# A layer-norm, Gaussian-attention and feed-forward layer on 8 cores: 1/deviation refined on GpSimd, kernel rows on ScalarE, six slots, a later b2

### Which function is being tuned?

```python
xn  = layernorm(x)                          # x: (4, 4096, 1024), eps 1e-5
v   = xn @ input_weights.T                  # 8 heads of 128
p   = inv_norm * exp(-0.5 * ((k - q - off) / std)**2)   # fixed Gaussian rows, std 1, 2, 4, 8
att = einsum('hqk,bhkd->bhqd', p, v)        # only a band matters
h   = relu(xn @ w1 + b1)                    # w1: (1024, 4096)
out = x + att @ output_weight.T + h @ w2 + b2
```

### What was edited?

- From tile 5 on, the Newton step (with the addition of eps) is done by GpSimd in five small operations with a semaphore between dependent ones; VectorE keeps statistics and normalisation. ScalarE's Ln takes the variance with eps as a bias, and does its Ln and Exp for tiles 10 to 16 one tile earlier in its order.
- The scale by the sign and the normalisation factor of the Gaussian rows move from GpSimd into ScalarE's Square and Exp.
- Six slots for the normalised tiles instead of four.
- b2 is loaded by SyncE after the output weight has landed, instead of after x tile 9, and the DMA transposes wait for it no more. It is added by GpSimd behind the projection's residual add; the first feed-forward sum waits for it.
- The first load of w1 waits no more for the output weight to have landed.

```diff
--- before.py
+++ after.py
@@ -47,6 +47,9 @@
           (0, 768, 256), (1, 768, 256), (2, 768, 256), (3, 768, 256)]
 
 XT = 9
+
+NP = 5
+NSLOT = 6
 VORDER += [(t, gq * 512, 512) for t in range(4, NT) for gq in range(2)]
 
@@ -90,11 +93,9 @@
     att = at("att", 8 * OWN, BF16, ATT_AT)
     wout_sb = at("wout_sb", 8192, BF16, WOUT_AT)
 
-    xntm = [at(f"xntm{i}", 1024, BF16, ATT_AT + i * 2048) for i in range(4)]
+    xntm = [at(f"xntm{i}", 1024, BF16, ATT_AT + (0, 2048, 4096, 6144, 28672, 30720)[i]) for i in range(NSLOT)]
     g0 = at("g0", GW, F32, ATT_AT + 8192)
-    gs = at("gs", GW, F32, ATT_AT + 8192 + 1536)
     psq = [at(f"psq{k}", PCOL[k], F32, ATT_AT + 12288 + k * 1536) for k in range(4)]
-    pex = [at(f"pex{k}", PCOL[k], F32, ATT_AT + 18432 + k * 1536) for k in range(4)]
     xh = at("xh", 1024, F32, ATT_AT + 24576)
 
     w1p = [at(f"w1p{i}", 8 * PW, BF16, (WIN_AT, V_AT + 16384)[i]) for i in range(2)]
@@ -144,15 +147,14 @@
             sync.dma_start(xin(0)[:, :], xp[0:128, :]).then_inc(s_x[0], 16)
             sync.wait_ge(s_x[6], 16)
             sync.dma_start(small_sb[:, :], small[:, :]).then_inc(s_small, 16)
-            sync.wait_ge(s_x[9], 16)
-            sync.dma_start(b2_sb[:, :], b2t[:, :]).then_inc(s_b2, 16)
             sync.wait_ge(s_x[NT - 1], 16)
-            sync.wait_ge(s_b2, 16)
             for t in range(XT, NT):
                 sync.wait_ge(s_xn, t + 1)
                 sync.dma_start_transpose(
                     xn.rearrange("p (c n) -> p c n", c=8)[:, :, t * 128:(t + 1) * 128],
-                    xntm[t % 4][:, :]).then_inc(s_xd[t - XT], 16)
+                    xntm[t % NSLOT][:, :]).then_inc(s_xd[t - XT], 16)
+            sync.wait_ge(s_wout, 16)
+            sync.dma_start(b2_sb[:, :], b2t[:, :]).then_inc(s_b2, 16)
 
             for g2 in range(32 * (NPIECE - 1), NF2):
                 o, col, n = out_group(g2)
@@ -187,14 +189,25 @@
 
             g.iota(g0[:, :], pattern=[[-1, GW]], base=REACH[3], channel_multiplier=1,
                    allow_small_or_imprecise_dtypes=True).then_inc(s_iota, 1)
-            g.wait_ge(s_iota, 1)
-            g.wait_ge(s_small, 16)
-            g.tensor_scalar(gs[:, :], g0[:, :], small_sb[:, 32:33], None, op0=ALU.mult).then_inc(s_g, 1)
-            for k in range(4):
-                inv = float(np.float32(1.0 / (STD[k] * math.sqrt(2.0 * math.pi))))
-                g.wait_ge(s_pexp, k + 1)
-                g.tensor_scalar(prob[:, POFF[k]:POFF[k] + PCOL[k]], pex[k][:, :], inv, None,
-                                op0=ALU.mult).then_inc(s_prob, 1)
+
+            def root(t):
+
+                r, q, ve1 = rs[:, t:t + 1], nw[:, t:t + 1], ve[:, t:t + 1]
+                g.wait_ge(s_r0, t + 1)
+
+                done = 4 * (t - NP)
+                g.tensor_scalar(ve1, mv[:, 2 * t + 1:2 * t + 2], float(np.float32(EPS)), None,
+                                op0=ALU.add).then_inc(s_step, 1)
+                g.tensor_tensor(q, r, r, op=ALU.mult).then_inc(s_step, 1)
+                g.wait_ge(s_step, done + 2)
+                g.tensor_tensor(q, q, ve1, op=ALU.mult).then_inc(s_step, 1)
+                g.wait_ge(s_step, done + 3)
+                g.tensor_scalar(q, q, -0.5, 1.5, op0=ALU.mult, op1=ALU.add).then_inc(s_step, 1)
+                g.wait_ge(s_step, done + 4)
+                g.tensor_tensor(r, r, q, op=ALU.mult).then_inc(s_root, 1)
+
+            for t in range(NP, NT):
+                root(t)
             g.wait_ge(s_xd[NT - 1 - XT], 16)
             g.dma_start(wout_sb.rearrange("p (c n) -> p c n", c=8),
                         woutt.rearrange("(c p) n -> p c n", p=128)).then_inc(s_wout, 16)
@@ -212,16 +225,15 @@
                 ).then_inc(s_w2[p % 2], 16)
 
             g.wait_ge(s_vmm, len(VORDER))
-
-            g.wait_ge(s_wout, 16)
             load_w1(0)
-            g.wait_ge(s_b2, 16)
-            for o in range(NO):
-                g.wait_ge(s_xn, o + 1)
-                g.tensor_tensor(acc[o][:, :], acc[o][:, :], b2_sb[:, :], op=ALU.add).then_inc(s_xb, 1)
             g.wait_ge(s_amm, 32)
             load_w2(0)
             load_w1(1)
+
+            g.wait_ge(s_b2, 16)
+            for o in range(NO):
+                g.wait_ge(s_y, 2 * (o + 1))
+                g.tensor_tensor(acc[o][:, :], acc[o][:, :], b2_sb[:, :], op=ALU.add).then_inc(s_xb, 1)
             g.wait_ge(s_omm, 32)
             load_w2(1)
             for p in range(2, NPIECE):
@@ -386,6 +398,9 @@
                 v.bn_stats(st6[t % 2][:, 0:6], xin(t)[:, 0:512])
                 v.bn_stats(st6[t % 2][:, 6:12], xin(t)[:, 512:1024])
                 v.drain()
+                if t >= NP:
+                    v.bn_aggr(mv[:, 2 * t:2 * t + 2], st6[t % 2][:, :]).then_inc(s_var, 1)
+                    return
                 v.bn_aggr(mv[:, 2 * t:2 * t + 2], st6[t % 2][:, :])
                 v.drain()
                 v.tensor_scalar(ve[:, t:t + 1], mv[:, 2 * t + 1:2 * t + 2], float(np.float32(EPS)),
@@ -393,18 +408,21 @@
 
             def normalise(t):
                 r, q = rs[:, t:t + 1], nw[:, t:t + 1]
-                v.wait_ge(s_r0, t + 1)
-                v.scalar_tensor_tensor(q, r, ve[:, t:t + 1], r, op0=ALU.mult, op1=ALU.mult)
-                v.drain()
-                v.tensor_scalar(q, q, -0.5, 1.5, op0=ALU.mult, op1=ALU.add)
-                v.drain()
-                v.tensor_mul(r, r, q)
-                v.drain()
-                if 4 <= t < XT + 4:
-                    v.wait_ge(s_xt, t - 3)
-                elif t >= XT + 4:
-                    v.wait_ge(s_xd[t - 4 - XT], 16)
-                v.tensor_scalar(xntm[t % 4][:, :], xin(t)[:, :], mv[:, 2 * t:2 * t + 1], r,
+                if t >= NP:
+                    v.wait_ge(s_root, t - NP + 1)
+                else:
+                    v.wait_ge(s_r0, t + 1)
+                    v.scalar_tensor_tensor(q, r, ve[:, t:t + 1], r, op0=ALU.mult, op1=ALU.mult)
+                    v.drain()
+                    v.tensor_scalar(q, q, -0.5, 1.5, op0=ALU.mult, op1=ALU.add)
+                    v.drain()
+                    v.tensor_mul(r, r, q)
+                    v.drain()
+                if NSLOT <= t < XT + NSLOT:
+                    v.wait_ge(s_xt, t - NSLOT + 1)
+                elif t >= XT + NSLOT:
+                    v.wait_ge(s_xd[t - NSLOT - XT], 16)
+                v.tensor_scalar(xntm[t % NSLOT][:, :], xin(t)[:, :], mv[:, 2 * t:2 * t + 1], r,
                                 op0=ALU.subtract, op1=ALU.mult).then_inc(s_xn, 1)
 
             def att_odd(c):
@@ -418,10 +436,11 @@
                     o, gq = divmod(og, 2)
                     dst = acc[o][:, gq * 512:(gq + 1) * 512]
                     v.wait_ge(s_omm, og + 1)
-                    if gq == 0:
-                        v.wait_ge(s_xb, o + 1)
                     v.tensor_tensor(dst, pb[og % 4][:, :], dst, op=ALU.add).then_inc(s_y, 1)
 
+            v.memset(eps_sb[:, :], float(np.float32(EPS)))
+            for k in range(4):
+                v.memset(lninv[:, k:k + 1], -math.log(STD[k] * math.sqrt(2.0 * math.pi)))
             v.memset(one_sb[:, :], 1.0).then_inc(s_one, 1)
             v.wait_ge(s_i0, 1)
             v.tensor_scalar(id_sb[:, :], i0[:, :], 0.0, None, op0=ALU.is_equal).then_inc(s_id, 1)
@@ -445,6 +464,8 @@
             for g2 in range(NF2):
                 o, col, n = out_group(g2)
                 dst = acc[o][:, col:col + n]
+                if g2 < 32 and col == 0:
+                    v.wait_ge(s_xb, o + 1)
                 v.wait_ge(s_f2, g2 + 1)
                 v.tensor_tensor(dst, pb[g2 % 4][:, 0:n], dst, op=ALU.add).then_inc(s_fin, 1)
 
@@ -453,7 +474,10 @@
             def rstd(t):
                 r = rs[:, t:t + 1]
                 sc.wait_ge(s_var, t + 1)
-                sc.activation(r, ve[:, t:t + 1], AF.Ln)
+                if t >= NP:
+                    sc.activation(r, mv[:, 2 * t + 1:2 * t + 2], AF.Ln, bias=eps_sb[:, 0:1])
+                else:
+                    sc.activation(r, ve[:, t:t + 1], AF.Ln)
                 sc.drain()
                 sc.activation(r, r, AF.Exp, scale=-0.5).then_inc(s_r0, 1)
 
@@ -468,13 +492,16 @@
                 sc.copy(vt[:, t * 1024 + col:t * 1024 + col + n], pb[i % 4][:, 0:n]).then_inc(s_vev, 1)
 
             def kernel_row(k):
+
                 lo = REACH[3] - REACH[k]
                 if k == 0:
-                    sc.wait_ge(s_g, 1)
-                sc.activation(psq[k][:, :], gs[:, lo:lo + PCOL[k]], AF.Square,
-                              bias=one_sb[:, 0:1], scale=1.0 / STD[k])
+                    sc.wait_ge(s_iota, 1)
+                    sc.wait_ge(s_small, 16)
+                sc.activation(psq[k][:, :], g0[:, lo:lo + PCOL[k]], AF.Square,
+                              bias=one_sb[:, 0:1], scale=small_sb[:, 32 + k:33 + k])
                 sc.drain()
-                sc.activation(pex[k][:, :], psq[k][:, :], AF.Exp, scale=-0.5).then_inc(s_pexp, 1)
```

(23 more changed lines are left out.)

### What does the profiler show before the change?

One profiled execution on the slowest core, in us unless ns is written; L12 is line 12 of the kernel. 1 busy time (PEld: TensorE's weight loads), 2 busy tenths in 40 slices (PEclk: granted clock), 3 DMA queues, 4 the chain that ended last, 5 costly groups with the idle time before them and its releaser, 6 DMA issues.

```text
span 600.0 us, 7814 instructions; the slowest of 8 cores (594.4 to 600.0 us)
## 1 busy us (share of the span) xinstructions
PE 586.5 (98%) x3012; PEld 285.5 (48%) x3012; DVE 171.1 (29%) x315; ACT 136.8 (23%) x239; POOL 62.3 (10%) x56
## 2 busy tenths in 40 slices
PE   6998997999999999999999999999999999999998
PEld 6854473544444444444444444444444444444444
DVE  4687542543102030302122120303031211213033
ACT  2664650100240303031211213030302122120300
POOL 8000206990000000000000000000000000000000
PEclk9999998999999999999999999999999999999999
DMA  8994586409960000801700052080000000212034
GB/s 173 255 321 91 77 105 104 74 1 145 158 118 0 1 0 1 140 1 21 121 1 1 0 88 53 1 138 3 0 1 1 0 2 0 81 62 105 36 123 158
DMA packets 26420, 41.42 MB, mean 69 GB/s; under 512 B 9616, under 2 KB 9872, under 8 KB 26384
## 3 DMA queue, kind: packets, MB, share of 16 engines
q0 software_dynamic: 12752, 29.36, 26.9%
q1 hardware_dynamic: 13632, 11.55, 6.6%
HBM read 51.40 MB, written 8.39 MB: 100 GB/s over the span
## 4 chain that ended last, share of the span: by engine, by line
PE 86%; DMA 10%; POOL 2%; issue 0%; DVE 0%; ACTq 0%; ACT 0%; DVEq 0%; SPq 0%; POOLq 0%
PE pb L332 37%; PE pb L313 37%; PE pb L294 10%; DMA xh<-xp 6%; DMA wout_sb<-woutt 3%; PE pb L256 3%; POOL acc L168 1%; DMA xn<-xntm 1%; PE pb L276 1%; POOL win_sb L171 0%; DVE xntm L407 0%; ACTq L457 0%; DVE acc L449 0%; POOL i L177 0%; DVE nw L397 0%
## 5 line engine op out<-in xcount | busy, mean ns | idle before, releaser
L332 PE MATMUL pb<-w2p,hid 128*128 128x512 bf16 (+1 forms) x1032 | 223.5, 377 | 0.0
L313 PE MATMUL pb<-xn,w1p 128*128 128x512 bf16 x1024 | 223.5, 379 | 0.0
L449 DVE TENSOR_TENSOR acc<-pb,acc 128x512 f32<-128x512 f32 x129 | 88.7, 687 | 353.1 <-PE pb L332 353.1
L529 ACT ACTIVATE hid<-pb,small_sb 128x512 bf16<-128x512 f32 x128 | 87.9, 687 | 368.7 <-PE pb L313 368.7
L332 PEld LDWEIGHTS pb<-w2p,hid 128*128 128x128 bf16 x1032 | 101.1, 98 | 120.1
L313 PEld LDWEIGHTS pb<-xn,w1p 128*128 128x128 bf16 x1024 | 100.0, 98 | 121.0
L256 PE MATMUL pb<-win_sb,xn 128*128 128x512 bf16 (+1 forms) x336 | 60.8, 338 | 2.7 <-DMA xn<-xntm 1.8
L294 PE MATMUL pb<-wout_sb,att 128*128 128x512 bf16 x256 | 57.3, 387 | 3.3 <-DMA wout_sb<-woutt 3.3
L256 PEld LDWEIGHTS pb<-win_sb,xn 128*128 128x128 bf16 x336 | 32.3, 98 | 28.0 <-issue 3.6
L294 PEld LDWEIGHTS pb<-wout_sb,att 128*128 128x128 bf16 x256 | 25.4, 99 | 34.5 <-issue 5.8
L221 POOL TENSOR_TENSOR acc<-acc,b_sb 128x1024 f32<-128x1024 f32 x16 | 37.0, 2343 | 0.0
(11 more groups left out here) (33 smaller groups left out, 89.3 us busy)
## 6 DMA issues: line engine op xcount, KB each, us to landing
w1p<-w POOLq DMA_DIRECT2D x4, 2048.0 KB, 17.7
w2p<-w POOLq DMA_DIRECT2D x4, 2048.0 KB, 18.1
out<-acc SPq DMA_DIRECT2D x31, 256.0 KB, 2.0
acc<-xp POOLq DMA_DIRECT2D x15, 512.0 KB, 24.5
win_sb<-wint POOLq DMA_DIRECT2D x4, 512.0 KB, 14.8
wout_sb<-woutt POOLq DMA_DIRECT2D x1, 2048.0 KB, 19.0
acc<-xp SPq DMA_DIRECT2D x1, 512.0 KB, 4.2
xh<-xp POOLq DMA_DIRECT2D x1, 512.0 KB, 34.6
```

The costliest lines, as they stand in the source:

```text
L313: mm = pe.matmul(pb[4 + g1 % 4][:, :], w1p[p % 2][:, col:col + 128], xn[:, dc * TOK + c * 512:dc * TOK + (c + 1) * 512], start=(dc == 0), ...
L332: mm = pe.matmul(pb[g2 % 4][:, 0:n], hid[i % 2][:, b * 512 + tt * 128:b * 512 + (tt + 1) * 128], w2p[p % 2][:, b * 1024 + col:b * 1024 + c ...
L449: v.tensor_tensor(dst, pb[g2 % 4][:, 0:n], dst, op=ALU.add).then_inc(s_fin, 1)
L529: sc.activation(hid[i % 2][:, b * 512:(b + 1) * 512], pb[4 + g1 % 4][:, :], AF.Relu, bias=small_sb[:, blk:blk + 1]).then_inc(s_relu, 1)
```

### How fast was the old version?

| what | us |
|---|---|
| time, median of 3 (lowest to highest) | 600.38 (599.64 to 600.77) |
| profiled execution: time / span of the slowest core (core 2) | 601.5 / 600.0 |
| spans of the 8 cores | 594.4 (core 6) to 600.0 (core 2) |
| TensorE busy, core 2 | 586.5 |
| VectorE / ScalarE / GpSimd busy, core 2 | 171.1 / 136.8 / 62.3 |
| chain of waits, core 2: start of the feed-forward's first product | 155.12 |
| chain of waits, core 2: 64 projection products from 94.53 / 192 from 113.68 | 15.66 / 41.44 |
| chain of waits, core 6: load of the output weight, start / length | 73.79 / 16.32 |

### Faster or slower?

The kernel needs nearly the same time, 0.46% less.

The changed kernel takes 597.64 us (median of 22 runs), the kernel before beside it 600.77 us (22 runs); the ratio is 0.9954, 95% interval 0.9942 to 0.9965, so it is faster by 0.46%, or 2.8 us of 600.77. The ratio is taken over the fast executions alone; two after the change and one before, at 646 to 704 us, were slow ones. The profiled execution took 597.1 us; its slowest core is core 6.

What follows compares the result with a forecast made beforehand. The prediction took TensorE as the bound, losing time to late data in two places. Removing 1.5 us of stall and 3 to 4 us at the projection saves 4.5 to 5.5 us: 595.6 us, range 592.5 to 599.5.

Steps and rivals of the forecast that it cites:

- the second place: Projection on the slowest core: waits 3.27 us for the output weight, then 1.85 us more at a reduced clock.
- the sum: Slowest core: 1.5 us from the first transposes' stall and 3 to 4 us at the projection, 4.5 to 5.5 us.
- The chain: Last tile before the output weight's load: one tile (3.45 us) earlier, net some 2.4 us; with the clock 3 to 4 us.
- The Newton step on GpSimd: Last tile's chain: five small GpSimd operations, perhaps 2 us together, replace 0.9 us of VectorE.
- b2 out of the x stream: First DMA transposes: last x tile lands about 1.8 us earlier, and 1.5 us of the 1.75 us stall goes.
- the way to the other side: Shared queue: w1's load delays the unfinished output weight by 6 us or more, about 604 us; slower 0.11.
- The clock: First 64 projection products: 15.66 us at clock 0.83, 1.85 us too much; the low clock mostly goes.
- the bound: Core 6, without the first stall, already ends at 594.4 us, so the slowest core cannot gain much more.

### Why was the prediction right, and which terms were off?

The prediction said 595.6 us, 4.5 to 5.5 us off the slowest core, from two places: a stall of the value products on the first DMA transposes, and a late start of the projection. The kernel was faster, by 0.46% (600.77 to 597.64 us), inside the range of 592.5 to 599.5. The main cause is the second place: the chain of the last tile (Ln and Exp, Newton step, normalisation, transpose) ends earlier, so the output weight's load starts at 71.2 instead of 74.9 us in the mean of the cores, the projection's wait falls from 1.93 to 0.60 us, and the low clock behind that wait becomes rarer. The granted clocks of the executions show the last part: beside the experiments the slowest core of the kernel before had a mean clock of 0.997 or less in 25 of 27 executions; with the first load of w1 held back and the chain changed, no core of 11 executions had that; with ScalarE's order put back, four to eight cores of each execution had it. The gain was some 2 us short of the sum because b2's new place gave next to nothing and the early load of w1 took about 1 us back.

- **The chain, forecast at 3 to 4 us: right.** With only the chain changed (b2 loaded in its old place, w1 held back as before, b2 still added later) the kernel took 595.57 us beside 599.36 us, a ratio of 0.9938, or 3.8 us. With ScalarE's Ln and Exp put back by one tile, all else changed, it took 601.83 us beside 599.19 us, a ratio of 1.0044: without that shift nothing is won. The six slots and the moved scaling of the Gaussian rows were in all these runs, so their own part is not shown; in the profile before, no core's VectorE waits for a slot.
- **The Newton step on GpSimd, counted as a pure cost of about 1.1 us: wrong in kind.** Its chain is longer, by 0.8 us (1.72 us from Exp to normalisation, 0.93 on VectorE), but with the step left on VectorE the kernel took 598.45 us beside 599.19 us (0.9983). VectorE then needs 3.30 us per tile without a pause and, on the slowest core, is itself what the last tile waits for: it is normalised at 67.97 us instead of 66.39 on core 2. The move makes room for the shift.
- **b2 out of the x stream, forecast at 1.5 us: this term was mis-sized.** That b2 delays the x tiles was right: with b2 loaded in its old place and the first load of w1 held back, the last x tile landed at 47.5 us in the mean, with w1 alone held back at 45.6. But the two kernels took 595.57 and 595.35 us (0.9938 and 0.9935), 0.2 us apart. The stall of 1.75 us was read on one core of one execution; in that same profile four of the eight cores had none. And it was mostly not b2's: on the two cores with long stalls the first DMA transpose itself took 4.85 and 5.00 us, against 3.1 to 3.5 us on every core in all seven profiles of the changed kernel and its variants, with b2 in the stream or out of it. With b2 back in the stream the stall was 0.3 to 0.6 us on four cores in one run and nothing in the other.
- **The early load of w1: in the prediction only as the way to the other side, at 6 us and more, not in the sum.** The contention is small. Where w1 was issued at about 80 us, 2.39 to 2.51 MB moved in the mean while the 2.10 MB output weight was under way, and that load took 17.9 to 18.9 us; where w1 was held, 2.12 to 2.13 MB moved, and with the chain changed the load took 17.6 to 17.7 us. With the hold put back alone the kernel took 595.35 us, a ratio of 0.9935 to the kernel before against 0.9954 and 0.9950 for the whole change in two runs: the early load gives back 0.9 to 1.1 us by these ratios, and 0.7 us in the direct comparison beside the chain alone. The intervals of these ratios overlap, so the cost in time is not shown beyond them; the bytes moved and the longer loads show the direction in every run. The feed-forward's first product starts at 150.71 us on core 6, so w1 had no need to come earlier.
- **The clock: right in direction.** On core 2 before the change a wait of 3.27 us was followed by a granted clock of 0.83 in the window around it and 64 products in 15.66 us; on core 6 after it a wait of 1.67 us by 1.00 and 13.97 us. With ScalarE's order put back, a wait of 4.87 us was followed by 0.66 and 16.08 us. The length of the wait alone does not decide: before the change core 5 waited 2.75 us and then took 13.97 us at a clock of 1.00, and with ScalarE's order put back core 5 waited 1.93 us and then took 15.66 us at 0.83.
- **The slowest core is another one.** The sum was made for core 2, which won 7.1 us (600.0 to 592.9). Core 6, named as the bound at 594.4 us, got slower by 1.2 us, with a load of 19.91 instead of 16.32 us, and sets the time at 595.6. These are one execution each, and the slowest core changes from execution to execution.

What stays open: the split between b2 and noise below 0.2 us; why the first transposes were slow on two cores before, and how much of the chain's 3.8 us is that stall; and whether the slower load of the output weight comes from its own core's w1 alone or also from that of other cores: in the runs with w1 held, both were later.

### What carries over to other kernels?

When a chain of small operations decides when a load may start, look at which engine that chain queues on: moving a step to a slower engine paid here (a ratio of 0.9954 with the move and 0.9983 without), because the faster one, at 3.30 us per tile without a pause, could not follow the earlier order. A load that is not needed yet should not be queued behind one that an engine waits for, even on the same queue: here it lengthened that load by 0.2 to 1.3 us in the mean. And where the metric is the slowest of several cores, size a stall over all cores before it goes into the sum, and look at what it is made of: here a late start or a slow transfer.

### What was not expected of the hardware?

- A load that GpSimd issues behind another one does not wait for that one to be complete: 0.3 to 0.4 MB of w1 moved in the mean before the output weight had landed. The Trainium skill, page "DMA: Bandwidth & Descriptors", section "Why a DMA increments its semaphore by 16 and not by 1", says that one DMA runs on up to 16 engines that finish independently and that only the full count tells that all data have landed. The byte counts agree with that; which engines went on first, no run here shows.
- Five operations of one element per partition on GpSimd, 0.19 to 0.21 us each, went through in 1.38 us with a semaphore between dependent ones (64.83 to 66.21 us), about 0.34 us from start to start of dependent ones; the three of VectorE took 0.83 us to the start of the normalisation (70.05 to 70.88 us).
